# Seven PSUM banks instead of four for the expansion ring in the steps without attention

## The chip, the cores and the metric

The kernel runs on one core of a Trainium2 chip. The metric is the device time of one execution in microseconds. Before the change it is 6886.38 us, the median of three runs (6875.9 to 6892.18).

## The reference, cut to what matters

The input is eight images of 32 channels and 128 x 128 pixels. Two residual blocks follow each other, everything in float32:

```python
x = x + window_attention(group_norm(x))   # L0: 8 x 8 windows, 4 heads, k and v sampled at learned places
x = x + relu(batch_norm(deform_conv(group_norm(x))))   # L1: 3 x 3 taps, each at a learned offset

# deform_conv, per output pixel and tap k:
off  = conv3x3(x, w_off) + b_off                # 27 channels: 9 x (dy, dx), 9 masks
val  = bilinear(x, pixel + tap_k + off_k) * sigmoid(mask_k)
out  = einsum('bckhw,ock->bohw', val, w) + b
```

The change touches only how the deformable convolution's intermediate results pass through PSUM; what is computed stays the same.

## The kernel before, in words

The partitions hold four strips of 32 rows times 32 channels of one image. Each image is worked in eight steps (q = 0 to 7), and `quads` calls `quad(m, q)` on every engine for rounds m = 0 to 9. A step does three things beside each other where they exist (`shape`, L339 to 348): four windows' attention of image m (`attn`, m < 8), one unit of the deformable convolution of image m - 1 (`unit`, four image rows per strip), and eight columns of the key and value table of image m + 1 (`tabs`). Attention ends with m = 7. The eight steps of m = 8 and the single one of m = 9 therefore hold only the deformable convolution: nine steps without attention. The step q = 0 of a round ("edge") finishes the unit of the round before and also the group norm of the image just attended, so in m = 8 its first slots still hold the last two projections, the moments, the normalising of the padded image (VectorE, L1071) and the halo copies (SP, L414, L415).

Each engine runs its instructions in the order in which they are written, and `quad` writes them in twelve slots k = 0 to 11. For a unit:

- Slots 0 and 1: TensorE transposes two patches each (`cut_patch`, L1379) out of tiles that ScalarE has cut (`cut_tile`, L643); ScalarE copies the patches out of PSUM (L656).
- Slots 0 to 5: TensorE expands hat functions, three banks along x ("wide") and three along y ("tall"), both in `spread` (L1393). ScalarE copies the wide banks to three SBUF tiles (`evict_wide`, L665), waiting from the second slot on for the product that last read the tile. VectorE multiplies each tile by the tall bank into `samp` (`products`, L994). Between wide and tall TensorE writes offset taps (`offset_tap`, L1404) for the next unit, two per slot from slot 1 on; in edge steps they come in slots 6 and 7 instead.
- Slots 6 and 7: TensorE multiplies patches and `samp` (`values`, L1427), twelve banks, copied by VectorE (L1003) and ScalarE (L671) by turns.
- Slots 8 and 9: nine convolution taps (`conv_tap`, L1413), into the bank ACC.
- Slots 10 and 11: twelve rows of offset differences (`row`, L1438). ScalarE copies rows 0 to 7 (`distances`, L684); VectorE makes hats of them (L1019, L1024) and multiplies rows 8 to 11 (`tall_hats`, L1028, counted in `hy_ready`). The next step's first tall waits for all of `hy_ready`.

PSUM has eight banks here: SB0 and SB0 + 1 (scores and their transposes) and MISC (queries, keys, outputs) belong to attention, ACC to the convolutions, projections and norms, and RING to RING + 3 to a ring. `ring_of` (L90) lists the tasks of a step in the order in which TensorE fills a bank: patches, wide, tall, values, table columns, rows, 64 of them in a middle step without attention. Task number k takes bank RING + k % 4. Before TensorE writes a task, `free` (L1346) waits on the semaphore of the task four places earlier, or for the first four on the last rows of the step before. `spread` calls `free` for its three banks ahead of its first matmul.

Of the kernel before, what the change touches and what calls it, by code (L numbers as in the profile page):

```python
# [15 lines left out]
B, C, H, W = 8, 32, 128, 128  # L16
NB = P // C
# [9 lines left out]
NWS = SE // (2 * QK)  # L27
# [3 lines left out]
XC = W // NB  # L31
TC = 4
# [12 lines left out]
KG = 3  # L45
NE = KG * NB // 2
# [3 lines left out]
NP = len(PAIRS)  # L50
# [13 lines left out]
SB0, MISC, ACC, RING = 0, 2, 3, 4  # L64
# [25 lines left out]
def ring_of(unit, tabs, rows):  # L90

    order = []
# [16 lines left out]
def program(nc, x, const, far_const, weight, out):  # L109
    ctx = ExitStack()  # L110
    with ctx:
# [227 lines left out]
        def shape(m, q, mid):  # L339
# [8 lines left out]
            return edge, attn, unit, rows, tabs, n  # L348

# [222 lines left out]
        def _(act):  # L572
# [74 lines left out]
            def quad(m, q, mid=False):  # L647
                edge, attn, unit, rows, tabs, n = shape(m, q, mid)
                order = ring_of(unit, tabs, rows)
                bank = {task: RING + k % 4 for k, task in enumerate(order)}  # L650
# [150 lines left out]
        def _(dve):  # L801
# [180 lines left out]
            def quad(m, q, mid=False):  # L982
                edge, attn, unit, rows, tabs, n = shape(m, q, mid)
                order = ring_of(unit, tabs, rows)
                bank = {task: RING + k % 4 for k, task in enumerate(order)}
# [270 lines left out]
        def _(pe):  # L1256
# [82 lines left out]
            def quad(m, q, mid=False):  # L1339
                edge, attn, unit, rows, tabs, n = shape(m, q, mid)  # L1340
                order = ring_of(unit, tabs, rows)
                at = {task: k for k, task in enumerate(order)}
                bank = {task: RING + k % 4 for k, task in enumerate(order)}
                prep = not mid and m + 1 < B

                def free(task):  # L1346

                    k = at[task] - 4
                    if k < 0 and not unit:
                        if tabs:  # L1350
                            pe.wait_ge(tab_ready, (q - 2) * 8 + ((m + 1) * XC + at[task] - 3))
                        else:
                            pe.wait_ge(tab_ready, 2 * XC)
                        return
                    kind, i = order[k] if k >= 0 else ("rowb", 12 + k)
                    if kind == "pat":
                        pe.wait_ge(pat_ev, n * 4 + (i + 1))
                    elif kind == "wide":
                        pe.wait_ge(wide_ev, n * (NE * KG) + (i + 1))
                    elif kind == "tall":  # L1360
                        pe.wait_ge(samp_ready, n * (NE * KG) + (i + 1))
                    elif kind == "val":
                        pe.wait_ge((val_dve, val_act)[i % 2], n * NP + (i // 2 + 1))
                    elif kind == "tab":
                        pe.wait_ge(tab_ready, (q - 2) * 8 + ((m + 1) * XC + i + 1))
                    elif kind == "rowb":
                        pe.wait_ge(hy_ready, n * NB + (i - 2 * NB + 1))
# [376 lines left out]
```

## Time and profile before

| | |
|---|---|
| median of three runs | 6886.38 us |
| the profiled execution, its own time | 6898.68 us |
| its span, first to last instruction | 6896.8 us |
| mean granted TensorE clock, share of 2.4 GHz | 0.812 |
| busy share of the span: PE, VectorE, ScalarE, GpSimd | 69%, 62%, 38%, 64% |

The span is one execution on the chip; the times below are counted from its start. L numbers are lines of the kernel before. A row of the timeline gives start, duration, engine, line, operation, shapes, how many instructions were merged, and in brackets the idle time of the engine before it with what ended it. A float32 matmul of the program shows as two instructions. PE's ends are modelled, and a PE that is busy need not be working at its peak. PEclk is the granted clock of TensorE: 0.50 is 1.2 GHz, 1.00 is 2.4 GHz. A row of the windows gives the stretch, its length, the busy us and instructions of PE, weight loads, VectorE, ScalarE and GpSimd, PEclk, the DMA share and GB/s. A row of the waits gives who waited for whom, us in total, how often, and the longest.

### The profile page before, as it was taken

The numbers are of one execution on the slowest core, as the hardware profiler recorded it, in microseconds if no ns is written. First come the engines' busy times: TensorE is split into PE (matmuls) and PEld (weight loads), VectorE is DVE, ScalarE is ACT, GpSimd is POOL, SyncE is SP. The second block draws the span as 40 slices with busy tenths as digits, with TensorE's granted clock in tenths as the row PEclk, the third lists the DMA queues.
The fourth block names the chain that finished last, engine by engine and source line by source line (L and its number), as shares of the span: only waits on it lengthen the run. The fifth ranks groups of instructions, "written<-read, shape, count | busy, mean of one in ns | idle before, by whom it ended". The sixth has DMA issues, their size and how long they took to land.

```text
span 6896.8 us, 154367 instructions
## 1 busy us (share of the span) xinstructions
PE 4757.5 (69%) x62060; PEld 2630.9 (38%) x62061; DVE 4303.6 (62%) x5672; ACT 2602.2 (38%) x4591; POOL 4382.8 (64%) x4258
## 2 busy tenths in 40 slices
PE   2344378878887888788877888788778878882100
PEld 1232234444444444444444444444444444441000
DVE  3545477777777777777777777777777763332221
ACT  1111134444444444444444444444444443331001
POOL 2777777777777777777777777777777730000530
PEclk8566579988988799979997999799989888876555
DMA  3122122212221222122212221222121110004127
GB/s 106 32 59 53 38 57 59 62 38 62 60 63 37 63 60 63 37 61 60 63 38 60 59 62 38 60 61 63 35 52 39 36 30 13 6 5 158 58 64 222
DMA packets 339323, 394.83 MB, mean 57 GB/s; under 512 B 78296, under 2 KB 213848, under 8 KB 337240
## 3 DMA queue, kind: packets, MB, share of 16 engines
q1 hardware_dynamic: 202968, 241.20, 11.7%
q0 software_dynamic: 135680, 143.93, 10.0%
q8 instruction: 510, 8.36, 0.5%
q14 instruction: 165, 1.35, 0.1%
HBM read 231.15 MB, written 152.11 MB: 56 GB/s over the span
## 4 chain that ended last, share of the span: by engine, by line
PE 42%; DVE 17%; POOL 13%; issue 10%; DVEq 6%; DMA 5%; ACT 5%; PEldq 1%; SPq 1%; ACTq 0%; PEld 0%; POOLq 0%
PE ps L1393 12%; POOL big L533 11%; PE ps L1404 6%; PE ps L1413 5%; PE ps L1427 4%; PE ps L1276 3%; PE ps L1307 3%; PE ps L1438 2%; DVEq L966 2%; PE ps L1379 2%; POOL big L554 2%; DVE big L994 2%; ACT big L665 2%; DVE big L965 2%; ACT big L684 2%
## 5 line engine op out<-in xcount | busy, mean ns | idle before, releaser
L533 POOL DMA_INDIRECT big<-kv_table,big x4096 | 4232.8, 1033 | 1352.6 <-issue 1241.5
L1393 PE MATMUL ps<-big,cst 32*64 32x256 f32 x18432 | 987.6, 435 | 315.5 <-ACT big L665 160.9
L994 DVE TENSOR_TENSOR big<-big,ps 128x512 f32<-128x512 f32 x1152 | 722.9, 683 | 732.4 <-PE ps L1393 729.8
L665 ACT ACTIVATE big<-ps 128x512 f32<-128x512 f32 x1152 | 604.1, 596 | 1114.7 <-PE ps L1393 1114.5
L1393 PEld LDWEIGHTS ps<-big,cst 32*64 32x64 f32 x18432 | 525.4, 148 | 900.8 <-issue 841.2
L1404 PE MATMUL ps<-big,wgt 128*128 128x512 f32 x1152 | 721.3, 717 | 0.0
L616 ACT ACTIVATE big<-big 128x1024 f32<-128x1024 f32 x256 | 270.5, 1057 | 892.8 <-DVE big L959 892.5
L1413 PE MATMUL ps<-big,wgt 128*128 128x512 f32 x1152 | 541.2, 617 | 30.2 <-DVE gm L835 22.3
L929 DVE TENSOR_TENSOR big<-big 128x1024 f32<-128x1024 f32 x256 | 314.4, 1228 | 337.9 <-DMA big<-kv_table,big 318.0
L1427 PE MATMUL ps<-big 64*32 64x144 f32 x16384 | 405.0, 330 | 135.3 <-DVE big L1003 63.6
L1317 PE MATMUL ps<-cst,big 128*128 128x128 f32 x2048 | 334.9, 318 | 214.5 <-ACT big L616 214.5
L1438 PE MATMUL ps<-big,cst 32*96 32x512 f32 x1536 | 377.0, 654 | 101.3 <-ACT big L684 98.6
L542 POOL MEMSET big<- 128x132 f32 x8 | 1.5, 225 | 695.8 <-ACTq L302 695.8
L1317 PEld LDWEIGHTS ps<-cst,big 128*128 128x128 f32 x2048 | 280.7, 164 | 338.9 <-issue 329.4
L953 DVE TENSOR_TENSOR big<-ps,wgt 128x1024 f32<-128x1024 f32 x256 | 312.8, 1222 | 147.5 <-PE ps L1307 147.2
L1427 PEld LDWEIGHTS ps<-big 64*32 64x32 f32 x16384 | 310.7, 121 | 221.0 <-issue 198.6
L635 ACT ACTIVATE big<-ps 128x1024 f32<-128x1024 f32 x256 | 262.2, 1024 | 319.9 <-PE ps L1317 319.9
L684 ACT ACTIVATE big<-ps,cst 96x512 f32<-96x512 f32 x512 | 307.9, 682 | 189.3 <-PE ps L1438 189.3
L1307 PE MATMUL ps<-big 32*64 32x256 f32 x4096 | 339.3, 445 | 49.4 <-DVE big L944 48.6
L1285 PE MATMUL ps<-big,wgt 128*64 128x64 f32 x2048 | 143.8, 274 | 306.9 <-DVE big L967 306.9
L671 ACT ACTIVATE big<-ps 128x432 f32<-128x432 f32 (+1 forms) x384 | 185.7, 492 | 374.5 <-PE ps L1427 370.7
L959 DVE TENSOR_TENSOR big<-big,mx 128x1024 f32<-128x1024 f32 x256 | 314.1, 1227 | 19.7 <-issue 0.9
(151 smaller groups left out, 6646.4 us busy)
## 6 DMA issues: line engine op xcount, KB each, us to landing
kv_table<-big SPq DMA_DIRECT2D x64, 1024.0 KB, 6.8
big<-kv_table,big POOLq DMA_INDIRECT x4096
big<-x SPq DMA_DIRECT2D x128, 256.0 KB
xn_dram<-big SPq DMA_DIRECT2D x8, 2112.0 KB
y_dram<-big SPq DMA_DIRECT2D x65, 256.0 KB, 2.0
x_dram<-big SPq DMA_DIRECT2D x64, 256.0 KB
big<-y_dram SPq DMA_DIRECT2D x32, 512.0 KB, 4.3
big<-x_dram SPq DMA_DIRECT2D x32, 512.0 KB, 5.6
```

Source lines behind the costliest of these rows:

```text
L533: pool.indirect_dma_start(gat[:, n % GB, s, :], None, kv_entries[m % 2], bass.IndirectOffsetOnAxis(ap=idx[:, j * NS + s:j * NS + s + 1], a ...
L665: act.activation(wide[:, r], ps[:, bank["wide", e * KG + r], :], ACT.Copy).then_inc(wide_ev, 1)
L684: act.activation((hx, hy)[r // NB][0:HR, r % NB, :], ps[0:HR, bank["row", r], :], ACT.Abs, bias=c("jb")[0:HR]).then_inc(d_ready, 1)
L929: dve.tensor_tensor(gv, gv, w4[:, bass.ds(j[0] * (NS * 4), NS * 4)].unsqueeze(2) .broadcast_to([P, NS * 4, KV]), ALU.mult)
L994: dve.tensor_tensor(samp.rearrange("p (b m k) s -> p m b k s", b=NB, m=KG)[:, r, b:b + 2, k], wide[:, r].rearrange("p (b s) -> p b s", b=2 ...
L1307: last = pe.matmul(ps[w2 * QK:(w2 + 1) * QK, SB0 + pair, :] .rearrange("p (n h k) -> p n h k", h=2, k=QK)[:, :, hp], qs[k, hp * QK:(hp + 1 ...
L1317: last = pe.transpose(ps[:, SB0 + k // 4, k % 4 * P:(k % 4 + 1) * P], s_sb[:, 2 * k:2 * k + 2, :].rearrange("p n q -> p (n q)"), c("ident"))
L1393: ins = pe.matmul(ps[a * 64:(a + 1) * 64, bank[name, e * KG + r], b * NQ * PP:(b + 1) * NQ * PP] .rearrange("p (q s) -> p q s", s=PP), c(n ...
L1404: ins = pe.matmul(ps[:, ACC, :].rearrange("p (t r q) -> p t r q", r=TS, q=TS), w("wof")[:, k * P:(k + 1) * P], pad[:, bass.ds(i * TS + (k ...
L1413: ins = pe.matmul(ps[:, ACC, :], w("wcb")[:, k * P:(k + 1) * P], vals[:, k, :], start=(k == 0), stop=(k == K2 - 1))
L1427: ins = pe.matmul(ps[b * C:(b + 1) * C, bank["val", 2 * t + a], (i - q0) * K2 * PP:(i - q0 + 1) * K2 * PP] .rearrange("p (k s) -> p k s", ...
L1438: pe.matmul(ps[0:HR, bank["row", r], :], c(("chx", "chy", "chm")[r // NB])[of, :], posc[of, :], start=True, stop=True).then_inc(rows_mm, 1)
```

## The change

A function `rings` writes down, once and ahead of the engines' programs, for every step and every task its bank and the semaphore count that frees it. It walks the steps in order, with one running position `at`. In steps with attention the list of banks is RING to RING + 3, as before. In steps without attention it also holds SB0, SB0 + 1 and MISC, seven banks in all; the position starts again at 0 there and then runs on from step to step, modulo seven (64 tasks are one more than nine turns). `last` keeps for each bank the event that empties it: ScalarE's copy, VectorE's product, and so on; the first use of the three added banks waits for attention's last reads of them (`pt_ev`, `o_out`). `free` becomes one wait on the noted event. The order of the tasks, `ring_of` under the new name `order_of`, stays, and so does every other instruction of the five engines.

```diff
--- before.py
+++ after.py
@@ -87,7 +87,7 @@
 WSPAN, NWEIGHT = spans(WEIGHT)
 
 
-def ring_of(unit, tabs, rows):
+def order_of(unit, tabs, rows):
 
     order = []
     for k in range(12):
@@ -346,6 +346,34 @@
             tabs = mid and m + 1 < B
             n = (m - 2) * NU + NU - 1 if edge else (m - 1) * NU + (q - 1)
             return edge, attn, unit, rows, tabs, n
+
+        def rings():
+
+
+            plan = {}
+            last = {RING + x: (tab_ready, XC - TC + x + 1) for x in range(4)}
+            wider = {SB0: (pt_ev, B * NWS), SB0 + 1: (pt_ev, B * NWS), MISC: (o_out, B * NWS)}
+            at = 0
+            for m in range(B + 2):
+                for q in range(8 if m <= B else 1):
+                    mid = 2 <= q < 6
+                    edge, attn, unit, rows, tabs, n = shape(m, q, mid)
+                    banks = [RING + x for x in range(4)] + ([] if attn else list(wider))
+                    at = 0 if m == B and q == 0 else at
+                    here = plan[m, q] = {}
+                    for kind, i in order_of(unit, tabs, rows):
+                        bank = banks[at % len(banks)]
+                        at += 1
+                        here[kind, i] = (bank, last.get(bank) or wider[bank])
+                        last[bank] = {"pat": (pat_ev, n * 4 + i + 1), "wide": (wide_ev, n * (NE * KG) + i + 1),
+                                      "tall": (samp_ready, n * (NE * KG) + i + 1),
+                                      "val": ((val_dve, val_act)[i % 2], n * NP + i // 2 + 1),
+                                      "tab": (tab_ready, (m + 1) * XC + (q - 2) * 8 + i + 1),
+                                      "row": (d_ready, (n + 1) * (2 * NB) + i + 1) if i < 2 * NB else
+                                      (hy_ready, (n + 1) * NB + i - 2 * NB + 1)}[kind]
+            return plan
+
+        plan = rings()
 
         block = ctx.enter_context(nc.Block())
 
@@ -646,8 +674,7 @@
 
             def quad(m, q, mid=False):
                 edge, attn, unit, rows, tabs, n = shape(m, q, mid)
-                order = ring_of(unit, tabs, rows)
-                bank = {task: RING + k % 4 for k, task in enumerate(order)}
+                bank = {task: b for task, (b, _) in plan[m, q].items()}
                 prep = not mid and m + 1 < B
 
                 def evict_patch(s):
@@ -981,8 +1008,7 @@
 
             def quad(m, q, mid=False):
                 edge, attn, unit, rows, tabs, n = shape(m, q, mid)
-                order = ring_of(unit, tabs, rows)
-                bank = {task: RING + k % 4 for k, task in enumerate(order)}
+                bank = {task: b for task, (b, _) in plan[m, q].items()}
                 prep = not mid and m + 1 < B
 
                 def products(e):
@@ -1338,37 +1364,13 @@
 
             def quad(m, q, mid=False):
                 edge, attn, unit, rows, tabs, n = shape(m, q, mid)
-                order = ring_of(unit, tabs, rows)
-                at = {task: k for k, task in enumerate(order)}
-                bank = {task: RING + k % 4 for k, task in enumerate(order)}
+                bank = {task: b for task, (b, _) in plan[m, q].items()}
                 prep = not mid and m + 1 < B
 
                 def free(task):
 
-                    k = at[task] - 4
-                    if k < 0 and not unit:
-                        if tabs:
-                            pe.wait_ge(tab_ready, (q - 2) * 8 + ((m + 1) * XC + at[task] - 3))
-                        else:
-                            pe.wait_ge(tab_ready, 2 * XC)
-                        return
-                    kind, i = order[k] if k >= 0 else ("rowb", 12 + k)
-                    if kind == "pat":
-                        pe.wait_ge(pat_ev, n * 4 + (i + 1))
-                    elif kind == "wide":
-                        pe.wait_ge(wide_ev, n * (NE * KG) + (i + 1))
-                    elif kind == "tall":
-                        pe.wait_ge(samp_ready, n * (NE * KG) + (i + 1))
-                    elif kind == "val":
-                        pe.wait_ge((val_dve, val_act)[i % 2], n * NP + (i // 2 + 1))
-                    elif kind == "tab":
-                        pe.wait_ge(tab_ready, (q - 2) * 8 + ((m + 1) * XC + i + 1))
-                    elif kind == "rowb":
-                        pe.wait_ge(hy_ready, n * NB + (i - 2 * NB + 1))
-                    elif i < 2 * NB:
-                        pe.wait_ge(d_ready, (n + 1) * (2 * NB) + (i + 1))
-                    else:
-                        pe.wait_ge(hy_ready, (n + 1) * NB + (i - 2 * NB + 1))
+                    over, count = plan[m, q][task][1]
+                    pe.wait_ge(over, count)
                     pe.sem_inc(pe_turn, 1)
 
                 def cut_patch(s):
```

## Rows read from the trace of the kernel before

**Rows 1.** The page: busy tenths of GpSimd in 40 equal slices of the span.

```profile
POOL 2777777777777777777777777777777730000530
```

**Rows 2.** Timeline, PE: first and eighth start of the patch transposes.

```profile
5719.98 1.94 PE L1379 MATMUL ps<-cst,big 128*128 128x128 f32 x8
...
6149.08 1.94 PE L1379 MATMUL ps<-cst,big 128*128 128x128 f32 x8 [0.24 <-issue]
```

**Rows 3.** Waits of 5625 to 6217 us: us in total, times, longest us.

```profile
PE ps L1393 <- DVE big L994: 25.0, 44, 2.1
PE ps L1393 <- ACT big L665: 24.4, 25, 1.3
```

**Rows 4.** Timeline, slot 2 of a middle step and the start of slot 3.

```profile
5858.76 1.11 PE L1393 MATMUL ps<-big,cst 32*64 32x256 f32 x24 [0.41 <-DVE big L994]
...
5859.80 1.26 PE L1404 MATMUL ps<-big,wgt 128*128 128x512 f32 x2
5859.87 1.57 ACT L665 ACTIVATE big<-ps 128x512 f32<-128x512 f32 x3 [4.99 <-PE ps L1393]
...
5861.10 1.11 PE L1393 MATMUL ps<-big,cst 32*64 32x256 f32 x24
...
5862.29 1.88 DVE L994 TENSOR_TENSOR big<-big,ps 128x512 f32<-128x512 f32 x3 [3.08 <-PE ps L1393]
...
5863.72 1.11 PE L1393 MATMUL ps<-big,cst 32*64 32x256 f32 x24 [0.33 <-DVE big L994]
```

**Rows 5.** Timeline, PE, wide and tall of slots 0 and 1 of that step.

```profile
5843.81 2.00 PE L1393 MATMUL ps<-big,cst 32*64 32x256 f32 x24
...
5847.05 2.00 PE L1393 MATMUL ps<-big,cst 32*64 32x256 f32 x24 [1.23 <-ACT big L665]
...
5851.30 2.00 PE L1393 MATMUL ps<-big,cst 32*64 32x256 f32 x24 [0.26 <-DVE big L994]
...
5855.24 2.00 PE L1393 MATMUL ps<-big,cst 32*64 32x256 f32 x24
```

**Rows 6.** Windows of that step: slots 0 and 1, slots 2 to 5.

```profile
5841.80:5857.20 15.40, 13.84 (x115) 7.16 (x115) 3.60 (x6) 6.57 (x12) 0.00 (x0) 0.50 0.00 1
5857.20:5877.10 19.90, 18.11 (x214) 7.57 (x208) 7.53 (x12) 6.30 (x12) 0.00 (x0) 1.00 0.00 1
```

**Rows 7.** Timeline, PE, five offset taps of the first step in a row.

```profile
5686.72 5.01 PE L1404 MATMUL ps<-big,wgt 128*128 128x512 f32 x10
```

**Rows 8.** Timeline, rows phase: eight ScalarE copies, four hat products.

```profile
5835.00 4.71 ACT L684 ACTIVATE big<-ps,cst 96x512 f32<-96x512 f32 x8 [0.34 <-PE ps L1438]
...
5841.04 2.48 DVE L1028 TENSOR_TENSOR big<-big,ps 96x512 f32<-96x512 f32 x4
```

**Rows 9.** Timeline, values and convolution; PE's waits, 5874 to 5890 us.

```profile
5879.52 1.78 PE L1427 MATMUL ps<-big 64*32 64x144 f32 x96 [2.41 <-DVE big L994]
...
5888.25 7.96 PE L1413 MATMUL ps<-big,wgt 128*128 128x512 f32 x18 [0.53 <-DVE big L1003]
...
PE ps L1427 <- issue: 1.7, 3, 1.3
```

**Rows 10.** Timeline of the first step: products of slot 1, normalising, values.

```profile
5653.00 1.88 DVE L994 TENSOR_TENSOR big<-big,ps 128x512 f32<-128x512 f32 x3
...
5668.59 2.41 DVE L1071 TENSOR_SCALAR big<-big,gm,rstd 128x4096 f32<-128x4096 f32 x1
...
5682.30 4.49 PE L1427 MATMUL ps<-big 64*32 64x144 f32 x144 [2.40 <-DVE big L994]
```

**Rows 11.** Timeline of the last step: wides of slots 1 and 2, values; its window.

```profile
6158.56 2.00 PE L1393 MATMUL ps<-big,cst 32*64 32x256 f32 x24 [0.26 <-DVE big L994]
...
6165.30 2.00 PE L1393 MATMUL ps<-big,cst 32*64 32x256 f32 x24 [1.51 <-DVE big L994]
...
6193.18 6.56 PE L1427 MATMUL ps<-big 64*32 64x144 f32 x240 [2.41 <-DVE big L994]
...
6151.00:6193.00 42.00, 26.02 (x297) 12.61 (x296) 11.29 (x18) 12.28 (x23) 0.00 (x0) 0.50 0.01 1
```

## The prediction, made before the change was run

> **What bounds the kernel now.** I read the page's slices first, then the waits of the stretch that the change touches, then the timeline of one step in it.
>
> The slices [rows 1] show GpSimd's gathers filling all but the ends; they stop in the 33rd of 40, a little after 5600 us. What follows up to about 6210 us are the nine steps without attention: the first (m = 8, q = 0), seven middle steps, and the last (m = 9). Nothing of the change lies outside them: with attention on, the plan gives the same four banks and the same counts, and the final stages are not touched. Seven middle steps take 429.1 us between the first and the eighth start of their patch transposes, 61.3 us each [rows 2].
>
> In this tail TensorE's expansion matmuls (L1393: three "wide" banks, then three "tall" banks, in each of slots 0 to 5) wait 25.0 us for VectorE's products and 24.4 us for ScalarE's copies [rows 3]. That is the ring of four: a tall needs the banks of wide 0 and 1 of its slot, and the next wide needs those of wide 2, tall 0 and tall 1.
>
> One slot of a middle step at 2.4 GHz shows the chain [rows 4]. Wide starts at 5858.76 and lasts 1.11; ScalarE starts copying at 5859.87, two of its three copies take 1.05, and tall starts at 5861.10; VectorE starts at 5862.29, two of its three products take 1.25, and the next wide starts at 5863.72. The period of 4.96 us is this chain, one link after the other. The offset taps (L1404) run inside the waits, so PE looks busy.
>
> **Slots 2 to 5 of a middle step.** With seven banks a wide waits for wide 1 of the slot before, and a tall for tall 1 of the slot before. PE may write one slot ahead, and its own work is the next bound. Wide or tall costs 1.04 (5858.76 to the tap at 5859.80, [rows 4]). A tap costs 1.00, a fifth of the 5.01 in which five taps pass unhindered [rows 7]. A slot is then 2 x (1.04 + 1.00) = 4.08. Next behind PE are VectorE with 1.88 per slot and ScalarE with 1.57 [rows 4]. ScalarE still waits for a product before it overwrites its SBUF tile, but one copy and one product make about 1.3, under VectorE's 1.88. From wide of slot 2 to the end of tall of slot 5 it is 18.35 now (5858.76 to 2.41 before 5879.52, [rows 4, 9]), and 3 x 4.08 + 1.04 + 1.00 + 1.11 = 15.4 then. **Gain 2.95.** Ends: 1.8, if only short visible waits of 0.15 to 0.4 go, seven of them, and 3.6.
>
> **Start of a middle step.** A step opens at 1.2 GHz: 0.50 granted from 5841.8 to 5857.2, and 1.00 in the next 20 us [rows 6]. Patch 0 now waits for row 8, the first hat product (5841.04 + 0.62, [rows 8]). With seven banks it waits for row 5, which ScalarE gives up after six of its eight copies, at 5838.5 [rows 8], so patches 0 and 1 move in front. Wide 0 waits for row 9, the second hat product, and starts at about 5842.4 instead of 5843.81 [rows 5]. Tall 0 needs no ScalarE copy of its own slot any more and follows at 5844.4 instead of 5847.05. Between it and wide 1 lie 4.25 [rows 5], in which ScalarE cuts two tiles and PE turns them; that stays. Wide 1 starts at 5848.7, 2.6 before 5851.30, and tall 1 a further 3.94 behind, as now [rows 5]. **Gain 2.5.** Ends: 1.4 (wide 0 alone) and 4.0 (the clock comes back sooner, as PE is denser). The rows' own phase, ScalarE's 4.71 and VectorE's hat products behind it [rows 8], is not shortened: no bank holds it up.
>
> **Values.** Slots 6 and 7 take 8.73 us, from 5879.52 to the convolution at 5888.25 [rows 9]. The 2.41 ahead of them is VectorE finishing its last products, and stays. A run of 96 matmuls takes 1.78, so 256 need 4.75; the last copy and its handover add 0.5; the waits for banks go. I keep the gaps for which the profile names no releaser ("issue"), 1.7 in this step [rows 9]: 4.75 + 0.5 + 1.7 = 7.0. **Gain 1.7.** Ends: 0, if the gaps grow by as much as the waits shrink, and 3.4, if they go. The rows show such gaps in this burst of small matmuls, and I take them to be instruction supply. The Trainium skill, "Runtime: NRT & Kernel Launch", section "Instruction fetch mechanics", says that an engine fetches its instructions ahead and that crossing a block is mostly hidden. By that rule the gaps would be something else that may go too, and the gain would stand at its upper end, 12 us more in seven steps.
>
> The middle steps give 2.95 + 2.5 + 1.7 = 7.15 each, times 7 = **50.0 us**.
>
> **First step.** Its products of slot 1 stay at 5653.00, since VectorE stands behind a projection that waits for a load [rows 10]. Tall 2 may start after two of the products (1.4 later) and takes 2.0 at the low clock. Slots 3 to 5 are then PE work without taps: 3.94 each, the distance from wide 1 to tall 1 in [rows 5], where a tap fills the place of the second half; 11.8 in all. Normalising the image (2.41, [rows 10]) mostly fits into the half of the time that VectorE has free, and I let it delay the chain by 0.8. Products and handover add 2.4. The values start at 5653.00 + 1.4 + 2.0 + 11.8 + 0.8 + 2.4 = 5671.4 instead of 5682.30. **Gain 10.9.** The halo copies that SP issues behind the normalising have 15.7 us now (5671.0 to the taps at 5686.72, [rows 7, 10]) and about 10 then. If they need all of the 15.7, the gain is 5.4, the lower end; 14 if the clock rises.
>
> **Last step.** No taps fill it, and its granted clock is 0.50 for 42 us in which PE is busy 26.0 [rows 11]. A slot takes 6.74 (6158.56 to 6165.30, [rows 11]), against 3.94 of PE work. With wide 1 moved from 6158.56 by the 2.6 above, five slots and the 2.4, the values start at 6155.96 + 19.7 + 2.4 = 6178.1 instead of 6193.18: 15.1. If the clock returns after slot 1, a slot is one tall, two products and two handovers (1.11 + 1.25 + 0.25 = 2.6): 20.4. I take **17**, nearer to the row of 0.50.
>
> **Sum:** 50.0 + 10.9 + 17 = 78. The profiled execution ran 6898.7 us, 12.3 over the median of 6886.4. That makes 6820.7 in its terms and **6808** for the median, 1.1% faster. The bounds add up to 43 and 104; they will not all fall on one side.
>
> **Rivals.** (a) *Only the idle that is shown goes.* PE would really be full and a tap 1.25 long in this place. Then 25.0 + 24.4 = 49 is the most [rows 3]: 6837. For it: PE is busy 18.1 of 19.9 us [rows 6]. Against: the tap of 1.00 [rows 7]. Chance 0.10.
>
> (b) *PE runs short of instructions.* The values gain nothing (12 less), and eight steps each get one more gap like the 1.7 (13.6 less) [rows 9]: 52 saved, 6834. Chance 0.10.
>
> (c) *The clock returns in the first and the last step*, as PE is denser there: 3 + 3 more, 6802, and down to 6790 with faster starts of the middle steps. Chance 0.15.
>
> (d) *Slower: the clock stays at 1.2 GHz through slots 2 to 5 of the middle steps.* A slot would be 2 x 3.94 = 7.9 [rows 5] instead of 4.96, so three and a half slots add 10.3; less 2.5 and 1.7 that is 6.1 a step, 43 in seven, less 26 from the two ends: 17 slower, 6903. It decides where the first tap of slot 2 takes 2.0 and not 1.0. Against: the clock returned there with more idle than would be left [rows 6]. Chance 0.03. The Trainium skill, "TensorE: Matmul & The Clock Gate", section "A second HAM failure mode: psum-queue depth-cycling", holds that cycling through PSUM banks with small idles between groups makes the clock swing between its two levels. The swing is in this trace, and by that rule it would go on; by the rows, less idle goes with the higher level.
>
> (e) *The ring does not matter*, because another wait (ScalarE's for a product, or the hat products) ends at the same time: 6886. Against: a slot's period is the sum of the ring's chain [rows 4]. Chance 0.03.
>
> **The numbers.** The forecast has 0.59 and holds the time at 6795 to 6825; the rivals are as above. 6788 to 6840 takes in (a), (b), (c) and most of the bounds, and leaves out (d), (e) and the tails. A measurement of this kernel can tell about 0.2%, 14 us, from no change. So faster 0.94, same 0.03, slower 0.03.
>
> **What would show it.** Middle steps of about 54 us; tall 0 straight behind wide 0; slots 2 to 4 near 4.1 with taps near 1.0; waits of L1393 far under 49 us; "issue" gaps of the values as before; values of the last step 24 to 29 us behind its patches, 44 now [rows 2, 11]. It is wrong if slots stay near 5, if the taps take 2.0, or if new gaps stand where the waits were.

## The result and the profile after

The changed kernel took **6807.8 us**, the median of four runs (6802.65 to 6812.59), against 6889.28 for the kernel before on the same chip: a ratio of 0.9886 (95% interval 0.9873 to 0.9899), 81.5 us less. The profiled execution ran 6812.08 us, with a span of 6810.3 and a mean granted clock of 0.817. In the changed kernel L1381 are the patch transposes, L1395 the expansions, L1406 the offset taps, L1415 the convolution, L1429 the values, L1440 the rows; VectorE's products are L1020 and its hat products L1054.

I cut both traces at the start of each convolution, which the timeline of PE shows in every step. Between the ten starts, in us:

| stretch | before | after | difference |
|---|---|---|---|
| first step, 5615.61 to 5701.26 before, 5611.28 to 5684.14 after | 85.65 | 72.86 | -12.8 |
| seven middle steps, to 6133.23 before, to 6071.51 after | 431.97 | 387.37 | -44.6 |
| last step, to 6201.07 before, to 6116.22 after | 67.84 | 44.71 | -23.1 |
| sum | 585.46 | 504.94 | -80.5 |

So nearly the whole difference lies in the nine steps. The spans of the two profiled executions differ by 86.5; the other 6 stand ahead of the first convolution (4.3) and behind the last (1.7), where the kernels are the same; the start of the first convolution scatters from 5596.0 to 5621.8 over the kernels of the experiments. One middle step after, in the timeline of PE, from its convolution to the next, with parts of slot 1 and of slots 3 to 5 left out:

```profile
5800.95 7.96 PE L1415 MATMUL ps<-big,wgt 128*128 128x512 f32 x18 [0.50 <-DVE big L1029]
5808.84 5.32 PE L1440 MATMUL ps<-big,cst 32*96 32x512 f32 x24
5814.10 1.09 PE L1381 MATMUL ps<-cst,big 128*128 128x128 f32 x8
5817.44 1.11 PE L1395 MATMUL ps<-big,cst 32*64 32x256 f32 x24 [2.25 <-DVE big L1054]
5819.09 2.00 PE L1395 MATMUL ps<-big,cst 32*64 32x256 f32 x24 [0.54 <-DVE big L1054]
5821.02 1.79 PE L1381 MATMUL ps<-cst,big 128*128 128x128 f32 x8
5822.74 1.11 PE L1395 MATMUL ps<-big,cst 32*64 32x256 f32 x24
...
5827.09 1.10 PE L1395 MATMUL ps<-big,cst 32*64 32x256 f32 x24
5828.13 1.25 PE L1406 MATMUL ps<-big,wgt 128*128 128x512 f32 x2
5829.31 1.10 PE L1395 MATMUL ps<-big,cst 32*64 32x256 f32 x24
5830.35 1.25 PE L1406 MATMUL ps<-big,wgt 128*128 128x512 f32 x2
5831.53 1.10 PE L1395 MATMUL ps<-big,cst 32*64 32x256 f32 x24
...
5842.44 1.11 PE L1395 MATMUL ps<-big,cst 32*64 32x256 f32 x24
5845.97 6.23 PE L1429 MATMUL ps<-big 64*32 64x144 f32 x256 [2.43 <-DVE big L1020]
5853.07 1.10 PE L1415 MATMUL ps<-big,wgt 128*128 128x512 f32 x2 [0.87 <-ACT big L698]
```

Beside [rows 4]: wide (5827.09), tap, tall (5829.31), tap and the next wide (5831.53) follow each other with no wait, and the slot is 4.44, the next two 4.34 and 4.35. Beside [rows 5]: the patches moved in front, tall 0 comes 1.65 behind wide 0, wide 1 3.65 behind tall 0. What is late now is VectorE's hat product: wide 0 stands 2.25 for it.

The waits of 5600 to 6135 us (us in total, times, longest):

```profile
PE ps L1429 <- DVE big L1020: 21.9, 9, 2.5
PE ps L1395 <- DVE big L1054: 20.3, 12, 2.2
...
PE ps L1395 <- DVE big L1020: 4.9, 5, 2.5
```

The 49 us that the expansions lost in [rows 3] are 4.9 for products and nothing to speak of for ScalarE's copies; 20.3 for the hat products are new.

The middle step shown is one of the short ones. In the first, the second and the fifth the clock is still at 1.2 GHz when slot 2 begins, and the slot takes 6.91, 5.28 and 6.96 from wide to wide. PE's timeline of slot 2 in the first of them:

```profile
5714.55 2.00 PE L1395 MATMUL ps<-big,cst 32*64 32x256 f32 x24
5716.48 2.08 PE L1406 MATMUL ps<-big,wgt 128*128 128x512 f32 x2
5718.49 1.86 PE L1395 MATMUL ps<-big,cst 32*64 32x256 f32 x24
...
5721.46 1.11 PE L1395 MATMUL ps<-big,cst 32*64 32x256 f32 x24
```

There is no wait in it either; from 5707 to 5719 PE is busy without a gap, with taps among the expansions, at a PEclk of 0.50. Before, slot 2 took 4.96 in all seven steps.

The windows of the first, some of the seven middle and the last step show PEclk behind the busy times, 0.72 to 0.94, and the longer middle steps are those with the lower clock:

```profile
5611.30:5684.10 72.80, 60.72 (x686) 30.96 (x682) 33.78 (x54) 29.90 (x51) 0.00 (x0) 0.72 0.14 38
5684.10:5743.10 59.00, 52.92 (x620) 24.65 (x621) 22.45 (x35) 22.94 (x44) 0.00 (x0) 0.80 0.05 18
...
5801.00:5853.10 52.10, 46.02 (x621) 22.91 (x621) 22.37 (x35) 22.97 (x44) 0.00 (x0) 0.93 0.03 7
...
5905.90:5964.50 58.60, 52.67 (x620) 24.96 (x621) 22.23 (x35) 23.07 (x44) 0.00 (x0) 0.80 0.02 6
...
6071.50:6116.20 44.70, 36.96 (x602) 21.45 (x603) 21.95 (x34) 22.38 (x41) 0.00 (x0) 0.89 0.03 8
```

The last step, PE's timeline from its patches to its values:

```profile
6084.66 1.09 PE L1381 MATMUL ps<-cst,big 128*128 128x128 f32 x8
...
6100.60 2.01 PE L1395 MATMUL ps<-big,cst 32*64 32x256 f32 x48 [0.42 <-DVE big L1020]
6103.22 2.02 PE L1395 MATMUL ps<-big,cst 32*64 32x256 f32 x48 [0.60 <-DVE big L1020]
6105.83 1.11 PE L1395 MATMUL ps<-big,cst 32*64 32x256 f32 x24 [0.60 <-DVE big L1020]
6109.35 6.12 PE L1429 MATMUL ps<-big 64*32 64x144 f32 x256 [2.41 <-DVE big L1020]
```

The slots here are 2.62 and 2.61, at 2.4 GHz (24 expansions in 1.11, as in [rows 4]); before they were 6.74 at 1.2 GHz [rows 11].

### The profile page after: what moved, and what is told of

Its sections match the earlier page's. It is cut to its first block, busy times and chain, and to the rows that moved or that the text cites. A ratio compares the mean times of both kernels' runs of the same rounds, so it can differ in the third digit from the quotient of the medians.

```text
span 6810.3 us, 154383 instructions
## 1 busy us (share of the span) xinstructions
PE 4694.4 (69%) x62060; PEld 2603.1 (38%) x62061; DVE 4301.5 (63%) x5672; ACT 2602.5 (38%) x4591; POOL 4391.9 (64%) x4258
## 4 chain that ended last, share of the span: by engine, by line
PE 39%; POOL 17%; DVE 16%; issue 10%; DVEq 6%; DMA 5%; ACT 5%; PEldq 1%; SPq 1%; ACTq 0%; PEld 0%; POOLq 0%
POOL big L561 15%; PE ps L1395 11%; PE ps L1406 7%; PE ps L1415 5%; PE ps L1429 4%; PE ps L1302 3%; PE ps L1333 2%; POOL big L582 2%; DVEq L993 2%; ACT big L711 2%; PE ps L1381 2%; DVE big L1020 2%; ACT big L692 2%; DVE big L992 2%; DVE big L986 1%
## 5 line engine op out<-in xcount | busy, mean ns | idle before, releaser
L1395 PE MATMUL ps<-big,cst 32*64 32x256 f32 x18432 | 968.6, 430 | 294.7 <-ACT big L692 137.0
L1020 DVE TENSOR_TENSOR big<-big,ps 128x512 f32<-128x512 f32 x1152 | 722.9, 683 | 663.8 <-PE ps L1395 660.1
L1395 PEld LDWEIGHTS ps<-big,cst 32*64 32x64 f32 x18432 | 515.3, 146 | 868.0 <-issue 812.6
L1406 PE MATMUL ps<-big,wgt 128*128 128x512 f32 x1152 | 719.2, 715 | 1.6 <-issue 1.6
L1415 PE MATMUL ps<-big,wgt 128*128 128x512 f32 x1152 | 539.9, 616 | 31.8 <-DVE gm L862 22.3
L1429 PE MATMUL ps<-big 64*32 64x144 f32 x16384 | 400.0, 332 | 119.5 <-DVE big L1029 70.1
L1440 PE MATMUL ps<-big,cst 32*96 32x512 f32 x1536 | 361.0, 635 | 94.7 <-ACT big L711 91.6
L1429 PEld LDWEIGHTS ps<-big 64*32 64x32 f32 x16384 | 311.1, 122 | 200.4 <-issue 177.4
L1302 PE MATMUL ps<-wgt,big 128*128 128x256 f32 x1024 | 307.6, 433 | 28.7 <-ACT big L617 22.6
```

The source lines that it names most:

```text
L1020: dve.tensor_tensor(samp.rearrange("p (b m k) s -> p m b k s", b=NB, m=KG)[:, r, b:b + 2, k], wide[:, r].rearrange("p (b s) -> p b s", b=2 ...
L1302: last = pe.matmul(ps[:, bank, r * 256:(r + 1) * 256], (xst if m or g % 2 == 0 else xst1)[:, r, x], w("wkv"), start=True, stop=True)
L1395: ins = pe.matmul(ps[a * 64:(a + 1) * 64, bank[name, e * KG + r], b * NQ * PP:(b + 1) * NQ * PP] .rearrange("p (q s) -> p q s", s=PP), c(n ...
L1406: ins = pe.matmul(ps[:, ACC, :].rearrange("p (t r q) -> p t r q", r=TS, q=TS), w("wof")[:, k * P:(k + 1) * P], pad[:, bass.ds(i * TS + (k ...
L1415: ins = pe.matmul(ps[:, ACC, :], w("wcb")[:, k * P:(k + 1) * P], vals[:, k, :], start=(k == 0), stop=(k == K2 - 1))
L1429: ins = pe.matmul(ps[b * C:(b + 1) * C, bank["val", 2 * t + a], (i - q0) * K2 * PP:(i - q0 + 1) * K2 * PP] .rearrange("p (k s) -> p k s", ...
```

## The experiments

Three questions were open. Are the three gains the ring's own, and what is in the last step's 23? How many banks does it take, and for which tasks? And what holds a slot at 4.35, when I had worked out 4.08? (That is a slot at 2.4 GHz.) Each edit stands against the changed kernel; tail is the sum of the nine steps (585.5 before, 504.9 after), and its parts are measured from convolution to convolution as above, in one profile of each kernel. In the four profiles that have the middle steps of the changed kernel these add up to 379 to 396, so a few us in a part are within the spread.

### The last step alone back to four banks

```diff
-banks = [RING + x for x in range(4)] + ([] if attn else list(wider))
-at = 0 if m == B and q == 0 else at
+banks = [RING + x for x in range(4)] + ([] if attn or m > B else list(wider))
+at = 0 if m >= B and q == 0 else at
```

> The changed kernel with the last step (m = 9) back on four banks; all else keeps seven. If the last step's gain comes from its own ring, it goes back from 44.7 to about 68 us between convolution starts, its expansion slots from 2.6 to 6.7, its granted clock to 0.50, and the time rises by 23 to about 6831. If the step was only faster because of what the steps before leave behind (clock, late stores), it stays near 45 and the time near 6808.

Measured: 6838.56 us, ratio to before 0.9927 (0.9902 to 0.9953). The last step is back at 67.62 (67.84 before), the first stays at 71.87 and the middle ones at 54.19. Its slots from the second on take 6.74 again. (The match with 67.84 is in part chance: wide 0 comes 1.7 later behind the convolution than before, and a brief return of the clock in slot 1 makes that up.) What the last step gained is its own ring's, 22.9 us.

### The same, with nine more offset taps in the last step

On top of the edit above. Each is an offset tap into ACC, which the convolution then clears; nobody reads the result. One stands behind the wide of slots 1 to 5 and one behind the tall of slots 1 to 4, as in a middle step.

```diff
 spread(k, 0)
 ...
+if m > B and k in taps:
+    filler_tap(taps[k])
 spread(k, 1)
 ...
+if m > B and k in taps and k < 5:
+    filler_tap(taps[k] + 1)
```

> As e1, and nine offset taps whose result nobody reads are written into the bank ACC between the wides and talls of the last step's slots 1 to 5, as the middle steps have them: more work for TensorE, no bank more. If the low clock makes half of that step's cost on four banks, the taps keep TensorE busy, the clock comes back as in a middle step of before, slots fall from 6.7 to about 5.0, and the step takes some 6 to 8 us less than in e1 (60 to 62, time about 6824). If banks alone count, the slots stay at 6.7 or grow towards 8, and the time is at or above that of e1.

Measured: 6832.76 us, 0.9919 (0.9892 to 0.9947). With more work the last step got 7.8 us shorter, 59.85, at a granted clock of 0.86 against 0.67. Its wides, in PE's timeline:

```profile
6093.81 1.11 PE L1395 MATMUL ps<-big,cst 32*64 32x256 f32 x24 [0.27 <-DVE big L1020]
...
6098.77 1.11 PE L1395 MATMUL ps<-big,cst 32*64 32x256 f32 x24 [0.41 <-DVE big L1020]
```

A slot is 4.96 on four banks at 2.4 GHz, the period of the middle steps in [rows 4]; 6.74 was the same chain at 1.2 GHz. So of the 6.74 - 2.62 = 4.1 us that a slot of the last step lost by the change, 1.8 is what the clock alone is worth on four banks. By the times of whole executions the two kernels are not apart (0.9919 and 0.9927); the gain is read from the step.

### Five banks, and six

```diff
-banks = [RING + x for x in range(4)] + ([] if attn else list(wider))
+banks = [RING + x for x in range(4)] + ([] if attn else list(wider)[:1])
```

(`[:2]` for six.)

> The changed kernel with five banks in the steps without attention. Theory: TensorE's own work bounds slots 2 to 5 of a middle step as soon as a ring lets it write half a slot ahead, so five banks give the middle slots the same 4.4 us as seven. They lose 1.5 us at the start of each step (wide 0 waits for the last hat product, tall for a copy of its own slot), about 0.5 in the values, and 1.2 per slot in the last step: 20 us, about 6829. Rival: the gain goes with the number of banks, a third of it for each: 6862, with slots of about 4.8.

Measured: 6838.2 us, 0.9929 (0.9903 to 0.9955), 9 over the theory.

> The same with six banks. Theory: as seven but for the last step, where a tall waits for three products instead of two (slots of 3.2 instead of 2.6, some 3 us), and 0.3 to 0.5 us at the start of a step: 6812 to 6815. Rival, a third of the gain per bank: 6835.

Measured: 6829.2 us, 0.9918 (0.9894 to 0.9942), 14 over the theory. By the ratios the fifth bank gives 0.7%, the sixth 0.1%, which the intervals do not separate from nothing, and the seventh 0.3%, where they just meet: I had the sixth too large and the seventh too small.

| banks | first step | middle step, mean (clock) | last step (clock) | tail |
|---|---|---|---|---|
| 4 | 85.65 | 61.71 (0.84) | 67.84 (0.62) | 585.5 |
| 5 | 81.52 | 56.59 (0.85) | 61.25 (0.64) | 538.9 |
| 6 | 73.67 | 57.48 (0.82) | 53.14 (0.65) | 529.2 |
| 7 | 72.86 | 55.34 (0.87) | 44.71 (0.89) | 504.9 |

At 2.4 GHz the middle slots are not where five, six and seven differ. A slot on six banks, PE's timeline:

```profile
5943.18 1.11 PE L1395 MATMUL ps<-big,cst 32*64 32x256 f32 x24
...
5947.52 1.10 PE L1395 MATMUL ps<-big,cst 32*64 32x256 f32 x24
```

That is 4.34, as with seven and with five. What differs is how often the low clock reaches slot 2: in none of the seven middle steps on five banks, in four on six (5.36 to 7.03 a slot), in three on seven. In the last step on six banks the clock stays at 1.2 GHz (the last row is the window of slots 1 to 5, PEclk 0.50):

```profile
6095.14 9.53 PE L1395 MATMUL ps<-big,cst 32*64 32x256 f32 x120
6105.08 3.71 PE L1395 MATMUL ps<-big,cst 32*64 32x256 f32 x48 [0.41 <-DVE big L1020]
6109.18 3.71 PE L1395 MATMUL ps<-big,cst 32*64 32x256 f32 x48 [0.40 <-DVE big L1020]
...
6094.80:6117.00 22.20, 19.17 (x242) 9.88 (x241) 9.16 (x15) 8.67 (x17) 0.00 (x0) 0.50 0.01 2
```

A slot of 4.10 holds 0.40 of waiting and 3.71 of work; with seven it is 2.62. My first reading was that the waits of 0.40 go with the low clock. The row ahead of them, five halves (a half is one wide or one tall, 24 instructions) in 9.53 us at 1.2 GHz, leaves that open: two of its halves start some 0.3 late, which a merged row does not show. The first step of the changed kernel speaks against it, five halves without any gap, 1.79 each and so at 1.2 GHz too:

```profile
5652.26 8.93 PE L1395 MATMUL ps<-big,cst 32*64 32x256 f32 x120
```

The next experiment asks whether the bank or the clock makes the difference.

### Six banks, with four more taps in the last step

As above, the added taps stand in slots 1 and 2 only and nobody reads them.

```diff
+if m > B and k in (1, 2):
+    filler_tap(taps[k])
 spread(k, 1)
 ...
+if m > B and k in (1, 2):
+    filler_tap(taps[k] + 1)
```

> Six banks, and in the last step four filler taps in slots 1 and 2 whose result nobody reads (the output is not touched). With six banks the last step waited 0.40 us in each slot and stayed at a granted clock of 0.65, slots of 4.10, 53.1 us from convolution to convolution; with seven it had no wait, 0.89, slots of 2.62, 44.7 us. Theory: the waits of 0.40 cost little by themselves, it is the clock that they go with; with the clock lifted once by the fillers it stays up, slots 4 and 5 take 2.6 to 3.1, the values 4.5 to 5, and the last step comes to 46 to 50 us in spite of four more taps; the time falls to 6820 to 6826. Rival: six banks are short by themselves, or the waits let the clock fall again as soon as the fillers end; slots 4 and 5 stay at about 4.1, the last step takes 54 to 58 us, and the time is 6829 or more.

Measured: 6848.03 us, 0.9936 (0.9919 to 0.9952); the last step 55.03. The time is the rival's, the slots are the theory's. (That seven banks have no wait in the last step, as the expectation says, is not so: at the high clock they wait 0.4 to 0.6 a slot for products, as shown above.)

```profile
6129.27 2.08 PE L1415 MATMUL ps<-big,wgt 128*128 128x512 f32 x2
...
6137.14 1.11 PE L1395 MATMUL ps<-big,cst 32*64 32x256 f32 x24 [0.71 <-ACT big L692]
6138.54 1.11 PE L1395 MATMUL ps<-big,cst 32*64 32x256 f32 x24 [0.29 <-DVE big L1020]
6139.98 1.11 PE L1395 MATMUL ps<-big,cst 32*64 32x256 f32 x24 [0.33 <-ACT big L692]
```

(L1415 is the added tap here.) The clock came back, but only with the fourth tap, so three of them cost 2.08 each. From there a slot took 2.84, with waits of 0.3 to 0.7 in it, and not 4.10. Six banks are thus 0.2 us a slot short of seven by themselves; the other 1.3 of the 4.10 went with the clock. To lift it in this way cost more than it gave: the step is 1.9 longer than on six banks without the taps. The rest of the 19 us between the two kernels lies outside it, in parts that the edit leaves alone, with 5 in the middle steps, so the time of the whole decides little here.

### Seven banks for the expansions alone, or for all but them

```diff
-bank = banks[at % len(banks)]
-at += 1
+own = banks if kind in ("wide", "tall") else banks[:4]
+bank = own[at[len(own)] % len(own)]
+at[len(own)] += 1
```

(`not in` for the other; `at` counts each set by itself.)

> Seven banks only for the wides and talls of the steps without attention; patches, values and rows turn in the old four. Theory: most of the gain is in the expansion slots, so about 70 of the 81 us stay: values take 8.5 us again instead of 7.1 (10 us over seven middle steps), about 6818. Rival: values and rows carry a third or more of the gain: 6835 or above.

Measured: 6832.8 us, 0.9936 (0.9916 to 0.9957), 15 us over what was expected and near the rival; tail 521.4: 64 of the 80.5 us stay by the traces, 53 of 81.5 by the medians. The first step is 72.77, a middle one 57.2, the last 48.26. Patches 0 and 1 wait for a hat product again and patches 2 and 3 for a product: PE stood 1.52 there in one step.

> The reverse: seven banks for patches, values and rows, four for wides and talls. Theory: only the values' 1.4 us per middle step and a part of the earlier patches are left, slots are 5.0 again and the last step has its 6.7 per slot and the low clock: 10 to 15 us saved, about 6876. Rival (the seven banks matter most where a step begins and ends): 6850 or below.

Measured: 6869.11 us, 0.997 (0.9958 to 0.9982), 7 us under what was expected; tail 556.5: 29 us less by the traces, 17 by the medians. The slots are 4.96 and, in the last step, 6.75 again, as forecast. The expansions' share is the main one, as both expectations had it. Whether the shares overlap is not shown: 64 + 29 is more than 80.5, but the profiled execution of the kernel before was 12 over its median, and 53 + 17 is less than 81.5. Nor do the edits part the two cleanly, since both sets of banks hold RING to RING + 3: in this kernel the expansions wait 15.3 us for copies of patches, which they do on neither four banks nor seven.

### Both offset taps of a slot behind its tall

```diff
-if not edge and k in taps:
+if not edge and attn and k in taps:
     offset_tap(taps[k])
 spread(k, 1)
+if not edge and not attn and k in taps:
+    offset_tap(taps[k])
 if not edge and k in taps and k < 5:
     offset_tap(taps[k] + 1)
```

> The changed kernel with both offset taps of a slot behind its tall, in the steps without attention, where one stood between wide and tall and one behind. The prediction took 4.08 for a slot of PE's own work and the trace after shows 4.35 with no wait. If the difference is a price for turning from a tap's 128-row matmuls to the expansion's small tiles and back, a slot has half as many turns and falls to about 4.2: 3 to 4 us less in all, 6804, which only the slots can show. If a tap is really 1.1 to 1.2 long at this clock whatever its neighbours, slots stay at 4.35. If the taps cover a bank's wait that no row names, wide to tall without a tap between opens a wait of some 0.3 in front of tall.

Measured: 6788.58 us, 0.9865 (0.9848 to 0.9881), better than expected. PE's timeline of two slots:

```profile
5767.54 1.97 PE L1395 MATMUL ps<-big,cst 32*64 32x256 f32 x48
5769.44 2.15 PE L1406 MATMUL ps<-big,wgt 128*128 128x512 f32 x4
5771.52 1.97 PE L1395 MATMUL ps<-big,cst 32*64 32x256 f32 x48
```

A slot is 3.98 instead of 4.35 with the same instructions. Only their order differs: two turns between the small tiles (32*64) and the whole array (128*128) instead of four, so a turn costs about 0.37 / 2 = 0.18. My 4.08 had left out the turn back from a tap. The Trainium skill, "TensorEngine Tiling (Array Packing)", section "Key Properties", says that a change of the tiling mode drains the engine. This run agrees, in that a turn has a price, and gives its size; what the engine does in it is not shown. The ninth tap now also runs while VectorE finishes the last products, and the values wait 1.24 instead of 2.43. In none of the seven middle steps does the low clock reach slot 2. The tail is 478.8.

### All four patches ahead of wide 0

ScalarE cuts tiles 2 and 3 in slot 0, PE turns them ahead of wide 0, and a bank that patch 0 or 1 held comes back earlier in the ring's order, so that it is taken as soon as it is free.

```diff
-order = []
+order = [("pat", s) for s in range(4)] if early else []
...
-if unit and k < 2:
+if unit and k < 2 and (attn or k == 0):
     cut_patch(2 * k)
     cut_patch(2 * k + 1)
+if unit and not attn and k == 0:
+    cut_patch(2)
+    cut_patch(3)
```

> A version that may be better than both: in the steps without attention all four patches are cut and transposed ahead of wide 0, where TensorE waits 2.25 us for the hat products, and the two patch banks that come free first are used again for wide 0. Theory: that wait is now the longest in the tail and is paid in full, so the 2 us of patches 2 and 3 and the 0.4 in front of them move into it: 2 to 3 us less in each of eight steps, 16 to 24 in all, about 6788. Rival: ScalarE's extra work ahead of wide 0's copies (two cuts and two copies, 2.4 us) delays them, product 0 starts later and the gain is lost again: 6808 or slower.

Measured: 6782.16 us, 0.9846 (0.983 to 0.9863). The 2.25 that wide 0 stood for the hat product are filled with the two patches; a middle step is 51.46, the last 41.58, and the clock of the middle steps is 0.92 instead of 0.87. New waits, 9.8 us in eight, stand before patch 2, for ScalarE's cuts.

### Both orders at once

> Both reorderings in the steps without attention at once: all four patches ahead of wide 0, and both offset taps of a slot behind its tall. Theory: the first saves in the start of a step (wide 1 no longer waits for the patches between), the second in slots 1 to 5 and at the values, so the two gains stand beside each other. Alone they took about 26 and 19 us off the changed kernel; slot 1 is counted in both, and faster slots let VectorE's products and ScalarE's copies come nearer to the bound, so I expect 33 to 42 together: 6766 to 6775 us, slots 2 to 4 near 4.0, middle steps of 47 to 49 us. Rival: VectorE becomes the bound at the start of a step (normal products and hat products, both needed early), the second change then gains little on top of the first: 6778 or more.

Measured: **6770.49 us** (6760.31 to 6771.64, five runs), 0.9822 (0.9808 to 0.9835), the fastest version here. The start of a step, a slot, and the window of the seven middle steps:

```profile
5854.82 1.18 PE L1391 MATMUL ps<-cst,big 128*128 128x128 f32 x8 [1.26 <-ACT big L676]
5855.93 1.11 PE L1405 MATMUL ps<-big,cst 32*64 32x256 f32 x24
...
5867.28 1.97 PE L1405 MATMUL ps<-big,cst 32*64 32x256 f32 x48
5869.19 2.15 PE L1416 MATMUL ps<-big,wgt 128*128 128x512 f32 x4
5871.26 1.97 PE L1405 MATMUL ps<-big,cst 32*64 32x256 f32 x48
...
5691.70:6031.10 339.40, 300.27 (x4340) 152.53 (x4341) 155.52 (x239) 162.77 (x302) 0.00 (x0) 0.97 0.03 9
```

(L1391 patches, L1405 expansions, L1416 taps.) Slots of 3.98 and middle steps of 48.5, at a clock of 0.97. The two gains stand beside each other; the rival, VectorE as the next bound, did not come.

### The changed kernel once more

No edit.

> The changed kernel as it is, beside the two others of this call on one chip, to have a second profile of the same program. Every theory expects 6800 to 6816 us. What is asked is the spread: if the length of a middle step is set by how long the clock stays low at its start, the nine steps will again differ by some 5 us from each other, the granted clock of a stretch going with its length, and the long ones need not be those of the first profile; if a step's length is set by its place (its data, its queue), the same steps will be long again.

Measured: 6819.82 us (6805.99 to 6823.12), 0.9891 (0.9876 to 0.9907). The median is 4 us over what I had bounded, and the ratio agrees with the first. The windows of three middle steps (the first, the third, the sixth):

```profile
5685.90:5746.80 60.90, 54.51 (x620) 25.12 (x621) 22.46 (x35) 22.89 (x44) 0.00 (x0) 0.78 0.05 17
...
5804.70:5861.50 56.80, 51.33 (x620) 24.73 (x621) 22.13 (x35) 23.29 (x44) 0.00 (x0) 0.82 0.02 6
...
5974.90:6027.20 52.30, 45.80 (x621) 22.86 (x621) 22.57 (x35) 22.89 (x44) 0.00 (x0) 0.93 0.03 7
```

Four of the seven steps repeat their length within 0.4 us, but the first is 1.9 longer, the third 4.7 and the fourth 2.0; and the fifth, 58.6 and 58.5 in these two, is 54.9 and 52.3 in the two kernels above that run the same middle steps. The place alone does not set the length; the clock goes with it. Neither branch of the question fits whole. Slot 2 is slow in the same three steps as in the first profile, 6.96, 5.20 and 6.93; in the first of the two other kernels no slot 2 is slow, in the second one (5.34). First and last step are 72.3 and 44.9 again.

## Why the prediction held, and where its steps missed

The forecast of 6808 met 6807.8, but its terms were off, in both directions, and a meeting so close is luck: the same kernel, run again, gave 6819.82. (The ends that the prediction states add up to 43 and 111, not to 104.)

**The bound** was read rightly: the chain of the ring set the period of a slot, and with it gone PE's own work does. The middle slots show no wait. Rival (a), that only the idle shown would go, is out as a sum: 49 us of shown idle became 80.5 us of time. Inside slots 2 to 5 its picture was nearer than mine: PE was full there, and a tap among expansions takes 1.18. Rival (e) is out by the time. So is (d) as a sum, but its mechanism came for one slot in two steps of seven, with taps of 2.08 and a slot of 6.9 where it was 4.96, and for a part of slot 2 in a third.

**Slots 2 to 5 of a middle step** were mis-sized. I had a gain of 2.95, from 4.08 a slot. In the four steps in which the clock is at 2.4 GHz throughout, they take 16.45 from wide 2 to the end of tall 5 (5827.09 to 5842.44 + 1.11) instead of 18.35: 1.9, near the lower end. In the other three they take 18.92, 17.28 and 18.96, so the mean is 17.28 and the gain 1.06, under the lower end; the second profile gives the same mean. The forecast had taken these slots at 2.4 GHz throughout, as they were before. The price of a tap, 1.00 out of five in a row [rows 7], does not hold between expansions: from tap to tall it is 1.18 (5828.13 to 5829.31). Pairing the taps brought the slot to 3.98, so the turns are the cause of the 4.35.

**The start of a middle step** gained more than the 2.5. From convolution to values a middle step lost 53.17 - 48.19 = 4.98 on average; less 1.06, the start has 3.9, at its upper end of 4.0. On average wide 0 comes 1.9 and wide 1 3.8 earlier behind the convolution, where I had 1.4 and 2.6. The moves came as told: patches in front, wide 0 1.43 behind the start of the hat products (1.36 forecast), tall 0 behind it. Part of it is clock, though that moves between executions: 0.84 before and 0.87 after over the middle steps, 0.85 in the second profile. I had tall 0 at 1.2 GHz and did not see the 2.25 that wide 0 now stands, which the patches of a later slot can fill.

**Values**: from their start to the convolution it is 7.15 on average instead of 8.54, so 1.4 where I had 1.7. The way was another. The "issue" gaps, which I kept, fell from 7.6 us in the middle steps before to 1.3 (to 4.6 in the second profile, where the values take 7.42), and the matmuls themselves took longer: 256 in 6.23 above, at a granted clock of 0.72 in that burst, where I had 4.75. In the fastest version, at a clock of 1.00, the burst has a gap of 1.5 again, and from values to convolution it is the same 7.1 (5879.64 to 5886.77). So the gaps stand mostly where the matmuls run at 2.4 GHz, though not in every such burst: the sixth middle step of that version has none. That fits instruction supply and does not show it; no run here removed the fetching. The Trainium skill, "Runtime: NRT & Kernel Launch", section "Instruction fetch mechanics", has block crossings mostly hidden; the upper end of 3.4 that I took from it did not come.

The middle steps gave 6.37 each, 44.6, where I had 7.15 and 50.0; with the 379 to 396 us of the four profiles it would be 36 to 53.

**First step**: 12.8 where I had 10.9. The working held: from the products of slot 1 to the values it was to be 18.4, and it is 17.9. In the timeline of VectorE:

```profile
5648.39 1.88 DVE L1020 TENSOR_TENSOR big<-big,ps 128x512 f32<-128x512 f32 x3
...
5658.16 2.42 DVE L1097 TENSOR_SCALAR big<-big,gm,rstd 128x4096 f32<-128x4096 f32 x1
```

The products start 37.1 us behind the convolution, as before (37.4), and the values at 5666.33. The halo copies did not need their old room: from values to convolution the step got 1.1 shorter (18.96 to 17.81).

**Last step**: 23.1 where I had 17. Here the clock returned, the condition of rival (c), and a slot is the 2.6 that I had worked out for it (one tall, two products, two handovers). I took a value near the row of 0.50 when the higher one was true. That is the step that failed; the 20.4 of that case was nearer; the rest I cannot put down to one row. In the first step, the other half of (c), the clock was 0.72 in one profile and 0.83 in the other, and the length 72.9 and 72.3: it did not matter there.

So 50.0 + 10.9 + 17 = 78 met 44.6 + 12.8 + 23.1 = 80.5: a term too large by 5.4 and two too small by 1.9 and 6.1. The forecast owes its closeness to that, and inside the middle steps slots too large by 1.9 and a start too small by 1.4 did the same: that is luck. Of rival (b) nothing came: no new gaps opened.

As for the clock, the swing between the two levels goes on, as the Trainium skill, "TensorE: Matmul & The Clock Gate", section "A second HAM failure mode: psum-queue depth-cycling", would have it: steps of the same instructions differ from 0.78 to 0.94 in these two profiles. On the whole it did not turn into a loss. But the prediction's reading that less idle goes with the higher level does not hold step by step: with PE busy from 5707 to 5719 without a gap the clock stayed at 1.2 GHz, and in three steps it came back later than in any step before.

**Open**: why a middle step on six banks had a lower clock in both profiles (0.82 and 0.81, 57.5 and 58.2 us) than on seven (0.87 and 0.85, 55.3 and 56.6), and on five no lower one (0.85); why the low clock reaches slot 2 in four steps and in six on six banks, in three, three, none and one on seven, and in none on five or with either new order; why the last step's clock came back in slot 1 on seven banks, in both profiles, and stayed down on six; and why the same step keeps the low clock for longer in one execution than in another.

## What to carry to other kernels

When idle PSUM banks can join a ring, work out the slot twice: as the chain of handovers, and as the bare work of the busiest engine at either clock; the gain lies between them only while the clock stays. An engine whose waits vanish may get its clock back sooner, as in the last step here, or later, as in three of the middle ones. Price an operation from rows in which it has the same neighbours: a tap among taps was not the tap between expansions. Once the waits are gone, look at the order: grouping what runs in the same tile shape, and filling the one wait that is left, took another 0.6% here (0.9886 to 0.9822) without any instruction less.

## What was not expected of the hardware

- A turn of TensorE between 32*64 tiles and the whole array cost about 0.18 us: a slot with four turns took 4.35, one with two 3.98, with the same matmuls.
- In the first step of the changed kernel TensorE worked through five halves (8.93 us) without a gap at 1.2 GHz, and the clock did not come back; in its last step, with waits of 0.6 in slots of 2.62, it stayed at 2.4 GHz. Idle alone did not tell which level held. In the last step on four banks the clock came back for good with nine taps added, which made the step 7.8 us shorter (without them it came back for some 3 us in slot 1), and on six banks with four; but with taps and without a gap the first middle step of the changed kernel stayed at 1.2 GHz for 12 us.
- Identical steps of one program took 51.9 to 60.9 us, going with a granted clock of 0.94 to 0.78; with both new orders they took 46.8 to 49.7 at 0.97 on average.
